# Fourier-feature attention and mixture of experts: k's angles in 64-row products, and another split of the squares

## The diff under test

The angles of a k unit were two products of 128 contraction rows and 512 columns, one for each tile of 128 tokens, with the four heads' blocks in `proj_stk` and zeros elsewhere. They become four products of 64 rows and 256 columns: two heads each, on the upper or the lower half of the rows, which write different banks of the unit. `k_at` gives the new place of a tile and a head. The residue of k units and of unit 15 is formed in column tiles of 32, as that of the other q units already was. Squares: GpSimd takes unit 5 and ScalarE unit 2 from VectorE.

```diff
-POOL_SQ = (1, 3, 8, 12)
-ACT_SQ = (7, 9, 11, 14)
+POOL_SQ = (1, 3, 5, 8, 12)
+ACT_SQ = (2, 7, 9, 11, 14)
@@
+def k_at(t, g):
+
+    return ((g // 2) * 4 + t * 2 + g % 2) * FEAT
@@ angles
-                        mm = pe.matmul(a[:, t * 512:(t + 1) * 512], stk[:, 0, hg, tok:tok + P],
-                                       proj_stk[:, :, :].rearrange("p g m -> p (g m)"),
-                                       start=True, stop=False, skip_group_check=True)
+                        for pair in range(2):
+                            rows, at = slice(pair * 64, pair * 64 + 64), k_at(t, 2 * pair)
+                            mm = pe.matmul(a[:, at:at + 2 * FEAT], stk[rows, 0, hg, tok:tok + P],
+                                           proj_stk[rows, 2 * pair:2 * pair + 2, :].rearrange("p g m -> p (g m)"),
+                                           start=(t == 0), stop=False, skip_group_check=True)
@@ reduce_turns
-                tiles = [slice(32 * i, 32 * i + 32) for i in range(G)] if HALF <= u < UNITS - 1 else [slice(0, P)]
                 for t in range(2):
-                    for cols in tiles:
+                    for cols in [slice(32 * i, 32 * i + 32) for i in range(G)]:
@@ kv_product
-                        at = (t * G + g) * FEAT
+                        at = k_at(t, g)
```

## The program it belongs to

```python
def _fourier_kernel(x, proj_mat):
    p = jnp.einsum('blhd,dm->blhm', x, proj_mat) / math.sqrt(D_HEAD)
    return jnp.concatenate([jnp.cos(p), jnp.sin(p)], axis=-1) / math.sqrt(D_KMAP)
q_prime = _fourier_kernel(q, proj_mat)          # q, k, v = x @ W.T + b, per head
k_prime = _fourier_kernel(k, proj_mat)
kv = jnp.einsum('blhm,blhd->bhmd', k_prime, v)
out = jnp.einsum('blhm,bhmd->blhd', q_prime, kv)
x = _layernorm(x + out.reshape(...) @ Wo.T + bo)
# then: 8 experts (128 -> 512 -> 128, relu), top 2 of a softmax, weighted sum
x = _layernorm(x + ffn(x))
```

## Where the time went without the edit

| | |
|---|---|
| time, median of 3 runs | 507.0 us (506.76 to 508.14) |
| profiled execution: time, span | 508.88 us, 507.0 us |
| TensorE busy | 465.8 us, 92% |
| VectorE busy | 410.4 us, 81% |
| ScalarE busy | 394.3 us, 78% |
| GpSimd busy | 348.6 us, 69% |
| one batch of attention, from the first k angles (166.89 us) to those of the next batch (205.50 us) | 38.6 us |

### Profiler output for the unedited kernel

How to read it: one execution, slowest core, us unless ns; L and a number is a source line. 1 busy time by engine, 2 the same in 40 slices (tenths; PEclk the granted TensorE clock), 3 DMA queues, 4 the chain that set the end, 5 groups by cost and what they waited for, 6 DMA issues and landing times.

```text
span 507.0 us, 12847 instructions
## 1 busy us (share of the span) xinstructions
PE 465.8 (92%) x4075; PEld 274.5 (54%) x4075; DVE 410.4 (81%) x914; ACT 394.3 (78%) x537; POOL 348.6 (69%) x439
## 2 busy tenths in 40 slices
PE   5699999999999999999999999898999889999723
PEld 3233344444344344344344444288999889999601
DVE  5798998998998898898898888676879856777455
ACT  3499999999999999999999979956465455565235
POOL 2152185886886886886886899856787777687545
PEclk9899999999999999999999999999999989999957
DMA  4776146246356246356235320222223322222194
GB/s 97 229 228 221 34 140 203 94 129 208 92 160 210 80 150 194 95 152 203 86 131 167 117 79 22 55 70 56 64 76 86 108 81 72 63 75 59 38 336 161
DMA packets 48581, 62.36 MB, mean 123 GB/s; under 512 B 8306, under 2 KB 24980, under 8 KB 48516
## 3 DMA queue, kind: packets, MB, share of 16 engines
q1 hardware_dynamic: 43568, 52.21, 34.3%
q0 software_dynamic: 4320, 8.95, 5.4%
q10 hardware_dynamic: 628, 0.38, 0.3%
HBM read 33.09 MB, written 28.42 MB: 121 GB/s over the span
## 4 chain that ended last, share of the span: by engine, by line
PE 76%; POOL 6%; DMA 5%; issue 4%; DVE 4%; SPq 3%; ACT 1%; DVEq 0%; ACTq 0%; POOLq 0%
PE ang L598 11%; PE ang L802 11%; PE misc L650 10%; PE ang L811 10%; PE misc L619 10%; PE ang L581 7%; PE ang L588 5%; PE misc L527 3%; PE misc L533 2%; PE misc L665 1%; PE ang L791 1%; DMA feats<-routed_dram 1%; PE misc L681 1%; DMA feats<-expert_dram 1%; DVE feats L1102 1%
## 5 line engine op out<-in xcount | busy, mean ns | idle before, releaser
L1094 DVE TENSOR_SCALAR turns<-ang 128x1024 f16<-128x1024 f32 x128 | 155.6, 1217 | 18.4 <-PE ang L581 12.5
L889 ACT ACTIVATE feats<-ang 128x1024 f32<-128x1024 f32 x128 | 133.9, 1046 | 19.7 <-PE ang L598 18.8
L890 ACT ACTIVATE feats<-ang 128x1024 f32<-128x1024 f32 x128 | 134.3, 1049 | 0.0
L1481 POOL TENSOR_TENSOR feats<-feats 128x1024 f32<-128x1024 f32 x32 | 64.1, 2002 | 57.5 <-ACT feats L890 57.1
L1102 DVE TENSOR_TENSOR feats<-feats 128x1024 f32<-128x1024 f32 x64 | 88.0, 1376 | 6.0 <-ACT feats L890 6.0
L1680 POOL DMA_INDIRECT expert_dram<-feats x71 | 69.8, 982 | 28.8 <-DVE feats L1405 19.8
L1650 POOL DMA_INDIRECT routed_dram<-rows_s,slots x64 | 71.8, 1122 | 18.9 <-issue 18.3
L970 ACT ACTIVATE feats<-experts 128x644 f32 x71 | 52.5, 739 | 36.7 <-DVE feats L1405 29.3
L802 PE MATMUL ang<-feats 128*128 128x128 f32 x568 | 77.0, 279 | 4.1 <-DVE feats L1357 2.1
L598 PE MATMUL ang<-turns,negi 128*32 128x512 f16 (+1 forms) x592 | 78.7, 386 | 1.8 <-DVE turns L1094 1.7
L811 PE MATMUL ang<-experts,feats 128*128 x568 | 76.3, 278 | 0.3 <-DVE feats L1365 0.3
(11 more groups left out here) (202 smaller groups left out, 576.7 us busy)
## 6 DMA issues: line engine op xcount, KB each, us to landing
parts_dram<-parts SPq DMA_DIRECT2D x64, 256.0 KB, 3.5
stk<-parts_dram SPq DMA_DIRECT2D x63, 256.0 KB, 2.8
feats<-routed_dram SPq DMA_DIRECT2D x72, 65.5 KB
experts<-ffn_W SPq DMA_DIRECT2D x16, 256.0 KB, 3.2
feats<-expert_dram SPq DMA_DIRECT2D x16, 256.0 KB, 5.5
out<-feats SPq DMA_DIRECT2D x8, 256.0 KB, 2.0
x_all<-attn_x SPq DMA_DIRECT2D x7, 256.0 KB, 5.3
expert_dram<-feats POOLq DMA_INDIRECT x71
```

The lines of the kernel that those rows point to most:

```text
L889: act.activation(f[:, 0, :], a, ACT.Sin, scale=TWO_PI)
L890: act.activation(f[:, 1, :], a, ACT.Sin, scale=TWO_PI / 2).then_inc(s["sines"], 1)
L1094: dve.tensor_scalar(turns[:, u % 2, :], ang[:, slot(ph, u), :], MAGIC, -MAGIC, ALU.add, ALU.add)\
```

## Expected

TensorE was taken to bound attention, with ScalarE nearly as full. Of 1.3 us saved a batch, 0.5 to 0.6 stays after ScalarE's floor and GpSimd's lateness: 4 to 5 us over eight batches, from 507 to 502.8 us, range 497.5 to 508.5.

## Measured

Change in run time: -1.3%.

| | before | after |
|---|---|---|
| time, median | 506.96 us (4 runs) | 500.35 us (499.29 to 501.3, 4 runs) |
| ratio | | 0.9871, 95% interval 0.9843 to 0.99 |
| profiled execution: time, span | 508.88 us, 507.0 us | 499.29 us, 497.5 us |
| one batch of attention, steady | 38.6 us | 37.4 us |

The kernel became 1.3% faster, 6.6 us.

The account below looks back on a forecast made before the run.

Parts of the forecast that it names:

- Narrow angles save about 1.3 us of TensorE's time a batch: TensorE, attention: four narrow products cost near 0.43 us against 0.47 or 0.66 for a k angle pair, saving 1.3 us a batch.
- the column-tiled residue neutral: TensorE, k units: the residue in column tiles is slower itself but the product behind it faster, so no net change.
- The 1.3 us reach the batch unless ScalarE or GpSimd hold them back: Attention: TensorE is the whole chain of waits; ScalarE's floor and GpSimd's lateness leave 0.5 to 0.6 of 1.3 us a batch.
- Two row halves go side by side: TensorE, k angles: products on two row halves can run side by side, so four narrow ones land near 0.43 us.
- ScalarE cannot go below 37.4 to 38.2 us a batch and caps the gain: ScalarE, attention: idle 1.3 to about 2 us in a 38.6 us batch, so it takes part of what TensorE gives.
- The square added to ScalarE is pure cost: ScalarE, attention: gains one square a batch, 1.10 us long, with the next instruction starting 0.95 us after it.
- VectorE loses two squares and is no limit: VectorE, attention: busy 40.61 of 45 us, it loses two squares a batch and does not limit the kernel.
- GpSimd's fifth square stalls TensorE by half a microsecond a batch: GpSimd, behind the normalizing: square 5 ends near 190.8 us, its reader started at 190.36; likely stall about 0.5 us a batch.
- The feared queue behind it: GpSimd: square 5, split and picks queued behind hold TensorE 2 us a batch, giving about 513 us; chance of slower 0.20.
- The sum: Whole kernel: 0.5 to 0.6 us a batch stays, over eight batches 4 to 5 us; expert stage unchanged; 502.8 us predicted.

## Review

### Why the prediction was right, and where its steps were not

The main cause of the 6.6 us has two parts. TensorE's k units became shorter, 1.84 us instead of 1.92 to 2.11. And the square of unit 2 moved away from VectorE, where it had stood still behind a GpSimd square and, once the units were short, delayed the rounding and the normalizing behind it. Both are needed. With the narrow angles and the column tiles but the old split of the squares the kernel took 502.6 us and a batch 38.32 us instead of 38.59. With the new split alone it took 509.2 us and 38.54 us, and together 500.35 us and 37.44 us.

- *Narrow angles save about 1.3 us of TensorE's time a batch.* Right in kind. The angles take 0.44 us, as foreseen (0.43). The step called the column-tiled residue neutral, and there it erred. It took a full-width residue at 0.45 us, its price behind full-width angles; behind narrow ones it costs 0.54 us. With the residue at full width again a k unit took 1.97 us, a batch 38.23 us and the kernel 507.42 us. The column tiles are a necessary third part. By units the saving is 5 x 0.27 + 3 x 0.08 = 1.6 us a batch, of which 1.15 came through. Twice a batch, in the change, the weight load of a residue waits for a rounding (0.27 and 0.30 us, at 166.43 and 172.83 us), and the residue starts 0.13 and 0.17 us late.
- *The 1.3 us reach the batch unless ScalarE or GpSimd hold them back.* This step failed: with the old split of the squares only 0.27 us of them reached it, because of VectorE (below).
- *Two row halves go side by side.* Not borne out: with neighbours on the same rows the angles took the same 0.44 us and the kernel 500.58 us.
- *ScalarE cannot go below 37.4 to 38.2 us a batch and caps the gain.* The size is right, at the lower end (with 2 us of idle time and one square of 0.95 us the lower bound comes to 37.55 rather than 37.4). ScalarE was busy for 45.00 of 45 us, and a sixth square on it made the batch 0.9 us longer and the kernel 507.08 us. That it alone stops the batch at 37.4 us is not shown. With the split of before but units 1 and 2 swapped, ScalarE had one square less, and the batch took 37.65 us.
- *The square added to ScalarE is pure cost.* Wrong. With unit 2 back on VectorE a batch took 38.1 us. On ScalarE this square has a place where it would otherwise wait: in the kernel with the old split ScalarE stood idle for 0.65 us behind TensorE's output projection.
- *VectorE loses two squares and is no limit.* This is the step that failed most. VectorE was idle for 10% of its time, but not where the square of unit 2 stood. In the kernel with narrow angles and the old split, issued 0.17 us after a GpSimd square, it lasted 2.83 us instead of 1.21. With the old counts of squares and only units 1 and 2 swapped between VectorE and GpSimd the kernel took 500.37 us, 37.65 us a batch against 38.32. In the kernel with the old split itself, the one batch without the collision took 37.52 us. So with the units short this was worth 0.7 to 0.9 us a batch, and it was not in the sum. While the units were long the same collision (2.46 us) cost nothing.
- *GpSimd's fifth square stalls TensorE by half a microsecond a batch.* Too dear: its weight load was late by 0.26 us at most, and its products lost nothing. The normalizing instructions ahead of the square took 3.75 us instead of 4.43, as one VectorE square fell beside them instead of three. The feared queue behind it did appear, but in the last batch only, where TensorE waited 2.00 us for the picks instead of 0.76.

The sum was 4 to 5 us and the time 502.8 us. That 500.35 us lies in the range is partly luck, since two errors went against each other. The shorter products alone were put at 1.3 us a batch and brought 0.27; the moved squares were put as a cost of 0.7 to 0.8 us and brought 0.88 on top.

From 1.15 us a batch one would expect 8 to 9 us. In the profiled executions the last q angles stood 5.7 us earlier. The first batch lost about 0.8 us, the six distances from the second batch to the last gained 7.0, and the last batch took 0.5 us more than before instead of 1.2 less (the picks). The expert stage does the same work in both. In the execution of before it was longer by 3.6 us (from the last q angles to the last expert product), with a granted clock of 0.91 between 405 and 425 us, where the execution of after had 1.00. That belongs to the execution; in the profiles of the variants the clock was 1.00 between 400 and 430 us.

The 0.8 us at the start go with the granted clock, too. In the five profiles where it was 0.75 or more between 20 and 25 us, before among them, the transposes of x in the second batch stood at 53.2 to 54.4 us. In the nine where it was 0.50 to 0.60, the change among them, they stood at 54.75 to 56.1 us. Whether the change makes the low clock likelier was not tested.

Open: why the run with the new split of the squares alone took 509.2 us as a median when its profiled execution took 506.67 us. Also open is why the kernels with unit 5 on VectorE, and with units 1 and 2 swapped, need 0.2 us a batch more than the change.

### What to carry to other kernels

When several engines are over 90% busy, a change on one of them shows its worth only after the next wait is gone, so test the parts singly and together before judging one of them. An engine's idle share says nothing of the place where a piece of work lands: look for instructions that last twice as long as others of their shape, and see what ran on GpSimd then. Whether such a collision costs anything is seen only at what waits behind it. And price an instruction behind the neighbour that it will have, not behind the one that it has now; the trace at hand may already show that pair once.

### What the runs showed of the hardware

- VectorE's squares, which read two inputs from SBUF, and instructions of GpSimd that read SBUF too excluded each other in the places shown above: 2.46 to 2.84 us instead of 1.21 for a VectorE square, 2.53 instead of 1.9 for a GpSimd square, and 1.19 instead of 0.2 us for a GpSimd subtraction of 4 elements a partition. The one issued second waited for the end of the first.
- What a product of TensorE costs depends on the shape ahead of it. In the chain of waits of the kernel before, a residue of 2 x 512 columns at full width took 0.45 us behind full-width angles and 0.54 us behind 32-row ones. The product with v behind a full-width residue took 1.00 us, behind one in column tiles 0.86.
- Four products of 64 rows and 256 columns took 0.44 us in either order of the row halves, two of 32 rows and 512 columns 0.43 us.
- The granted clock falls in places that differ between executions. Busy time by stretches, kernel before and then the change:

```profile
15.00:20.00 5.00, 1.41 (x6) 0.65 (x5) 2.48 (x10) 1.86 (x2) 0.00 (x0) 0.86 0.67 216
20.00:25.00 5.00, 4.61 (x29) 2.06 (x28) 4.83 (x7) 3.95 (x5) 1.93 (x2) 0.79 0.62 193
```

```profile
15.00:20.00 5.00, 1.42 (x12) 0.85 (x14) 2.59 (x11) 1.85 (x2) 0.00 (x0) 0.89 0.61 192
20.00:25.00 5.00, 5.00 (x38) 2.02 (x34) 4.83 (x7) 3.87 (x5) 2.07 (x3) 0.50 0.63 225
```

TensorE was busy for 1.4 of 5 us. In the next 5 us its granted clock was 0.50 in the change, the lower level of 1.2 GHz throughout, and 0.79 before, the lower level for a part of them. With the residue at full width, the clock was also 0.83 between 310 and 320 us of the profiled execution, in the last batch; that may be why 0.4 us less a batch showed nothing in that kernel's total, but it was not tested.
